# Start order, bias signal, filler products and new step order in a fused three-block layer

## The diff under test

The five transfers that the bias tables need (the bias, its mask, bq, and the key and value biases) are issued ahead of the other constants and have a semaphore of their own; the first exps of batch 0 stand ahead of the exp of the bias table. TensorE no longer waits for the first transfers before its list begins. Filler products on a constant of ones (warm) or on the identity (spare), whose output nothing reads, stand at several places of the head and the tail. The transposes of u and of u2 signal after each half. All ORDER, HEAD and TAIL lists are new; the maximum over zn (zmx) is one turn later, with a wait in zn. The core of the diff:

```diff
 ORDER_PE = (
-    "k0> w10> ... U> sc0 kv0 va0 sc1 q va1 sc2 den va2 ut ms0 num ms1 "
-    "lo v01 z01 wo2 wo01 v2 q0 xt h0 q1 u2t ").split()
+    "va1> sc2> den> va2> num> ms0> ut> ms1> lo> v01> z01> wo01> wo2> v2> q0> xt> q1> h0> u2t> k0> w10> w11> w12> w13> w14> "
+    "w15> k1> w2a> w2b> w2c> ktr> g0> g1> U> sc0 kv0 va0 sc1 q ").split()
 ORDER_ACT = (
-    "ek0 ek1 l2> eq sq0 sq1 lm0 xn lm1 db zl X xo zab0 zab1 zex zln vc xn2 hl0 hl1 hl2 ep hl3 em hs0 hl4 hl5 hs1 hn hs2 ktm "
-    "eg0 eg1 ").split()
+    "ktm>> eg0>> eg1>> ek0> ek1> eq> l2>> sq0> db> sq1> lm0> xn> lm1> zl> X> xo> zab0> zab1> zex> zln> vc> xn2> hl0> hl1> "
+    "ep> hl2> hl3> hl4> hs0> hl5> hs1> em> hs2> hn> ").split()
 ORDER_DVE = (
-    "qt1> kt0> nm0> lk1> lk2> kt1> add> sta3> S at0 zn egc> ekv0 ekv1 at1 sta1 at2 u tq ow0 rec ex ow1 og y x1 sta2 u2 scan "
-    "zmx dec sta0 lk0 qt0 ").split()
+    "qt0> lk1> sta0> kt0> kt1> qt1> lk2> zmx> nm0> add> sta3> S at0 zn ekv0 ekv1 at1 sta1 egc> at2 tq u rec ex ow0 ow1 og y "
+    "x1 sta2 u2 scan dec lk0 ").split()
...
 HEAD_PE = (
-    "kv0.0 gk1_turn q.0 den.0 num.0 xt.0 h0.0 kv0.1 q.1 den.1 ut.0 num.1 lo.0 v01.0 z01.0 v2.0 q0.0 xt.1 h0.1 q1.0 k0.0 "
...
+    "warm12 kv0.0 warm6 q.0 warm3 den.0 num.0 xt.0 gk1_turn warm8 h0.0 warm13 kv0.1 warm4 q.1 warm3 den.1 num.1 ut.0 lo.0 "
+    "z01.0 xt.1 h0.1 v01.0 v2.0 q0.0 k0.0 q1.0 k1.0 g0.0 ktr.0 g1.0 U.0 sc0.0 kv0.2 va0.0 sc1.0 ut.1 va1.0 sc2.0 lo.1 va2.0 "
...
 TAIL_PE = (
...
+    "w15.13 k1.14 w2a.13 w2b.13 w2c.13 ktr.14 g0.14 g1.14 U.14 sc0.14 "
+    "spare6 va0.14 sc1.14 spare3 va1.14 sc2.14 ut.15 va2.14 lo.15 ms0.14 z01.15 ms1.14 v01.15 v2.15 q0.15 q1.15 k0.15 "
...
 HEAD_ACT = (
-    "ew_exp ek0.0 ek1.0 gk1_keep eq.0 db.0 xo.0 hn.0 ...
+    "ek0.0 ek1.0 ew_exp eq.0 consts db.0 xo.0 hn.0 ek0.1 ek1.1 eq.1 db.1 gk1_keep xo.1 xn.0 ...
...
-        N_FIRST, N_CONST, N_LATE, N_W, N_FFN = 3, 10, 11, 12, 7
+        N_FIRST, N_BIAS, N_CONST, N_LATE, N_W, N_FFN = 3, 5, 5, 11, 12, 7
...
-            const(bq[:, 0:1], A["bq"])
+            bias(raw_m.rearrange("p (a b) -> p a b", a=2), A["w_biasT"].rearrange("(a p) b -> p a b", p=P))
+            bias(raw_mask, A["maskT"].rearrange("(a p) b -> p a b", p=P))
+            bias(bq[:, 0:1], A["bq"])
             for r in range(2):
...
+                bias(kvb[C * r:C * r + C, :], A["w_kv"][C:C + 1, :].rearrange("a (e d) -> d (a e)", e=2), slow=True)
...
-            pe.wait_ge(first_ready, 16 * N_FIRST)
             pe.wait_ge(prep_dve, 1)
+
+            def first_in():
+                pe.wait_ge(first_ready, 16 * N_FIRST)
...
-                mm(MX[0:C, L:L + 4], ident[:, 0:C], ident[:, 0:4], start=True, stop=True, skip_group_check=True)
+                mm(MX[0:C, L:L + 4], ones[:, 0:C], ones[:, 0:4], start=True, stop=True, skip_group_check=True)
...
-            def turned(src, o):
+            def turned(src, o, sem_done):
                 for c in range(KC):
                     for t, (t0, n) in enumerate(TILE):
                         last = nc.tensor.transpose(o[c][:, t0:t0 + n], src[0:n, t, c * P:(c + 1) * P], ident[0:n, 0:n])
-                return last
+                    last.then_inc(sem_done, 1)
...
+            def warm(n):
+                ob = ones[:].bitcast(BF16)[:, 0:P]
+
+                def do():
+                    for _ in range(n):
+                        mm(PS[5][:], ob, ob.unsqueeze(1).to_broadcast([P, 4, P]), start=True, stop=True)
+                return do
...
+            def spare(n):
+                def do():
+                    pe.wait_ge(hn_ready, B)
+                    busy(n)()
+                return do
...
             def ew_exp():
-                act.wait_ge(const_ready, 16 * N_CONST)
+                act.wait_ge(bias_ready, 16 * N_BIAS)
...
             def xn(w, bk, j, q, s):
-                act.wait_ge(ut_done, j + 1)
                 for c in range(KC):
+                    act.wait_ge(ut_done, j * KC + c + 1)
...
             def ew_mask():
+                dve.wait_ge(bias_ready, 16 * N_BIAS)
+                tt(raw_m, raw_m, raw_mask.rearrange("p a b -> p (a b)"), ALU.mult).then_inc(prep_dve, 1)
+
+            def ident_cast():
                 dve.wait_ge(const_ready, 16 * N_CONST)
                 v.tensor_copy(identb[:], ident[:])
-                tt(raw_m, raw_m, raw_mask.rearrange("p a b -> p (a b)"), ALU.mult).then_inc(prep_dve, 1)
...
             def zn(w, bk, j, q, s):
                 dve.wait_ge(r3_ready, j + 1)
+                dve.wait_ge(zmx_ready, j + 1)
```

More of the change, by code:

```diff
@@ L54 @@
 ORDER_PE = (
-    "k0> w10> w11> w12> w13> w14> w15> k1> w2a> w2b> w2c> ktr> g0> g1> U> sc0 kv0 va0 sc1 q va1 sc2 den va2 ut ms0 num ms1 "
-    "lo v01 z01 wo2 wo01 v2 q0 xt h0 q1 u2t ").split()
+    "va1> sc2> den> va2> num> ms0> ut> ms1> lo> v01> z01> wo01> wo2> v2> q0> xt> q1> h0> u2t> k0> w10> w11> w12> w13> w14> "
+    "w15> k1> w2a> w2b> w2c> ktr> g0> g1> U> sc0 kv0 va0 sc1 q ").split()
 ORDER_ACT = (
-    "ek0 ek1 l2> eq sq0 sq1 lm0 xn lm1 db zl X xo zab0 zab1 zex zln vc xn2 hl0 hl1 hl2 ep hl3 em hs0 hl4 hl5 hs1 hn hs2 ktm "
@@ L63 @@
+    "x1 sta2 u2 scan dec lk0 ").split()
 ORDER_POOL = (
-    "r2> xh> r0> hg> xb> r3> r1 ").split()
+    "r0>> hg>> r3>> r1> r2> xh> xb> ").split()
 HEAD_PE = (
[4 rows of a table removed]
-    "q0.2 xt.3 h0.3 q1.2 u2t.1 ").split()
-TAIL_PE = (
[4 rows of a table removed]
-    "up_turn w2a.15 w2b.15 w2c.15 busy25 ").split()
-HEAD_ACT = (
[4 rows of a table removed]
-    "ep.2 hl3.1 em.2 hs0.1 hl4.1 hl5.1 hs1.1 hn.3 hs2.1 ktm.2 eg0.2 eg1.2 ").split()
-TAIL_ACT = (
-    "xn.15 sq0.14 l2.14 zl.15 sq1.14 lm0.14 zab0.15 lm1.14 zab1.15 X.14 zex.15 zln.15 vc.15 ep.15 em.15 eg0.15 ktm.15 "
-    "eg1.15 xn2.14 hl0.14 hl1.14 hl2.14 l2.15 sq0.15 hs0.14 hl3.14 sq1.15 lm0.15 hl4.14 hl5.14 lm1.15 X.15 hs1.14 hs2.14 "
-    "xn2.15 hl0.15 hl1.15 hl2.15 hl3.15 hl4.15 hs0.15 hl5.15 hs1.15 hs2.15 ").split()
@@ L87 @@
-HEAD_DVE = (
[4 rows of a table removed]
-    "lk0.1 qt0.2 ").split()
-TAIL_DVE = (
[4 rows of a table removed]
-    "zmx.14 lk2.15 up_keep add.15 sta3.15 zn.15 zmx.15 ").split()
[3 rows of a table added]
+    "w15.0 h0.2 w2a.0 w2b.0 w2c.0 ktr.1 g0.1 g1.1 U.1 sc0.1 kv0.3 va0.1 sc1.1 q.3 ").split()
+TAIL_PE = (
[5 rows of a table added]
+    "w13.15 w14.15 w15.15 w2a.15 w2b.15 w2c.15 up_turn busy25 ").split()
+HEAD_ACT = (
+    "ek0.0 ek1.0 ew_exp eq.0 consts db.0 xo.0 hn.0 ek0.1 ek1.1 eq.1 db.1 gk1_keep xo.1 xn.0 zl.0 zab0.0 zab1.0 zex.0 zln.0 "
+    "vc.0 hn.1 ep.0 em.0 eg0.0 ktm.0 eg1.0 ek0.2 xn.1 l2.0 ek1.2 zl.1 sq0.0 sq1.0 lm0.0 zab0.1 lm1.0 zab1.1 X.0 zex.1 zln.1 "
+    "vc.1 eq.2 ep.1 xo.2 db.2 xn2.0 hl0.0 hl1.0 hl2.0 hs0.0 hl3.0 hl4.0 em.1 hl5.0 hs1.0 hs2.0 hn.2 ").split()
@@ L99 @@
+TAIL_ACT = (
[4 rows of a table added]
+    "hl5.14 hs1.14 hs2.14 xn2.15 hl0.15 hl1.15 hs0.15 hl2.15 hl3.15 hl4.15 hl5.15 hs1.15 hs2.15 ").split()
+HEAD_DVE = (
[4 rows of a table added]
+    "lk0.1 ").split()
+TAIL_DVE = (
[4 rows of a table added]
+    "lk0.15 lk1.15 zn.14 lk2.15 zmx.14 add.15 sta3.15 up_keep zn.15 zmx.15 ").split()
 HEAD_POOL = (
-    "r0.0 hg.0 r1.0 r0.1 hg.1 xb.0 r1.1 r2.0 xh.0 r0.2 hg.2 xb.1 r3.0 r1.2 ").split()
+    "r0.0 hg.0 r1.0 r0.1 hg.1 xb.0 r1.1 r2.0 xh.0 xb.1 ").split()
 TAIL_POOL = (
-    "r2.13 xh.13 r0.15 hg.15 r3.13 r1.15 xb.14 xb.15 r2.14 xh.14 r2.15 r3.14 xh.15 r3.15 ").split()
+    "r0.14 hg.14 r3.12 r1.14 xb.14 r2.13 xh.13 r0.15 hg.15 r3.13 r1.15 r2.14 xh.14 r2.15 r3.14 xb.15 xh.15 r3.15 ").split()
@@ L281, in fusion_layer @@
         PS += [PM[:, 0:512], PM[:, 512:1024]]
+        bias_ready = sem("bias_ready")
         const_ready = sem("const_ready")
@@ L477, in const, with bias @@
                 sp.dma_start(dst, src).then_inc(const_ready, 16)
+            def bias(dst, src, slow=False):
+                sp.dma_start(dst, src, allow_slow_non_contiguous=slow).then_inc(bias_ready, 16)
             def late(dst, src, slow=False):
@@ L586, in gk1_turn, with const_in @@
                 last.then_inc(prep_pe, 1)
+            def const_in():
+                pe.wait_ge(const_ready, 16 * N_CONST)
             def ew_in():
@@ L697, in ut @@
                 pe.wait_ge(h2_ready, j + 1)
-                turned(w.u, bk).then_inc(ut_done, 1)
+                turned(w.u, bk, ut_done)
             def by_feature(m, W, b, sem_done, waits):
@@ L805, in u2t @@
                 pe.wait_ge(u2_ready, j + 1)
-                turned(w.u2, bk).then_inc(u2t_done, 1)
+                turned(w.u2, bk, u2t_done)
             def w1(m):
@@ L859, in busy_0 @@
                 return do
-            alone = {"h0.0": late_in, "v01.0": weights_in, "gk1_turn": gk1_turn, "den.0": ew_in, "ut.0": gk1_in,
-                     "gate_turn": up_turn(qb, 7), "down_turn": down_turn, "up_turn": up_turn(qu, 12)}
+            def warm(n):
[4 more added lines that the diff above has]
+                return do
+            alone = {"kv0.0": first_in, "h0.0": late_in, "xt.0": const_in, "v01.0": weights_in, "gk1_turn": gk1_turn, "den.0": ew_in, "ut.0": gk1_in,
```

(23 more changed lines are left out.)

## The program it belongs to

```python
def _L0_tok_ref(x, ...):
    q, k, v = proj(Wq_w, Wq_b), proj(Wk_w, Wk_b), proj(Wv_w, Wv_b)
    ew = jnp.exp(w_bias * local_mask)
    ek = jnp.exp(k)
    num = jnp.einsum('ts,nsd->ntd', ew, ek * v)
    den = jnp.einsum('ts,nsd->ntd', ew, ek)
    y = jax.nn.sigmoid(q) * num / den
    h = y @ out_w + out_b + _flatten(x)
    return layernorm(h) * ln_g + ln_b

def _L0_attn_ref(x, ...):
    xn = _layernorm(x, ln1_w, ln1_b)
    q, k, v, g = xn @ Wq, xn @ Wk, xn @ Wv, xn @ Wg
    gk = jax.nn.log_sigmoid(xn @ Wgk1 @ Wgk2 + bgk2) / GLN
    o = _gla_scan(q, k, v, gk)
    x = x + (_rmsnorm(o, rms_w) * (g * jax.nn.sigmoid(g))) @ Wo
    xn2 = _layernorm(x, ln2_w, ln2_b)
    h = jax.nn.leaky_relu(xn2 @ W1 + b1, 0.01)
    return x + (h * h) @ W2 + b2

def reference(x, txt, ...):
    h = _L0_tok_ref(x, ...)
    h = jnp.concatenate([h, txt], axis=1)
    h = h + _L0_attn_ref(_layernorm(h), ...)
    return h + _L0_ffn_ref(_layernorm(h), ...)   # fake-quantized gate, up and down
```

## Baseline

| what | value |
|---|---|
| time, median of 3 runs | 920.41 us (918.61 to 920.63) |
| the profiled execution: own time, span | 920.06 us, 918.3 us |
| busy share of the span: TensorE, VectorE, ScalarE, GpSimd | 92%, 73%, 52%, 27% |
| matmuls, weight loads | 5273, 5273 |
| chain that ended last: TensorE, VectorE, ScalarE, issue | 73%, 12%, 6%, 6% |

### One profiled run, no edit

One profiled execution on the slowest core, in us unless ns is written; L12 is line 12 of the kernel. 1 busy time (PEld: TensorE's weight loads), 2 busy tenths in 40 slices (PEclk: granted clock), 3 DMA queues, 4 the chain that ended last, 5 costly groups with the idle time before them and its releaser, 6 DMA issues.

```text
span 918.3 us, 15575 instructions
## 1 busy us (share of the span) xinstructions
PE 848.8 (92%) x5273; PEld 593.7 (65%) x5273; DVE 669.5 (73%) x1687; ACT 475.5 (52%) x896; POOL 248.7 (27%) x221
## 2 busy tenths in 40 slices
PE   4689999999999999999999999999998999888896
PEld 3467777777767677776767676767675675444454
DVE  2458586868686868676767777676767885999798
ACT  2245363636363636363636354545453433998782
POOL 2221212121212121222222131313122110776054
PEclk9799999999999999999999999999997999999899
DMA  5200000000000000000000000000030000000033
GB/s 147 82 13 16 1 16 2 15 2 15 0 15 0 15 0 15 0 15 0 15 0 15 0 15 0 15 0 3 0 104 1 1 1 1 1 0 0 1 105 134
DMA packets 17990, 17.89 MB, mean 19 GB/s; under 512 B 3832, under 2 KB 15400, under 8 KB 17960
## 3 DMA queue, kind: packets, MB, share of 16 engines
q1 hardware_dynamic: 17960, 17.50, 6.2%
HBM read 12.04 MB, written 5.46 MB: 19 GB/s over the span
## 4 chain that ended last, share of the span: by engine, by line
PE 73%; DVE 12%; issue 6%; ACT 6%; SPq 1%; POOL 1%; DVEq 1%; ACTq 0%; DMA 0%; POOLq 0%
PE bank L825 14%; PE bank L814 12%; PE bank L706 9%; PE bank L733 9%; PE bank L660 7%; PE bank L685 3%; PE bank L692 2%; PE bank L801 2%; DVE arena L1461 2%; PE bank L772 2%; PE bank L786 2%; ACT wts L1116 1%; PE bank L852 1%; PE bank L722 1%; PE bank L714 1%
## 5 line engine op out<-in xcount | busy, mean ns | idle before, releaser
L1557 POOL TENSOR_TENSOR arena<-arena,poolc 128x3 f32<-128x3 f32 (+1 forms) x48 | 47.3, 985 | 423.9 <-DVE arena L1239 423.9
L825 PE MATMUL bank<-wts,arena 128*128 128x256 f32 (+1 forms) x576 | 127.3, 379 | 0.0
L706 PE MATMUL bank<-arena,wts 128*128 128x333 f32 x384 | 120.9, 445 | 0.3 <-DVE arena L1309 0.3
L825 PEld LDWEIGHTS bank<-wts,arena 128*128 128x128 f32 (+1 forms) x576 | 101.2, 176 | 24.0
L814 PE MATMUL bank<-arena,wts 128*128 128x333 f32 x384 | 112.9, 448 | 1.2 <-ACT arena L1061 0.2
L814 PEld LDWEIGHTS bank<-arena,wts 128*128 128x128 f32 x384 | 71.2, 189 | 40.6 <-ACT arena L1061 8.8
L1392 DVE TENSOR_TENSOR h<-bank,arena 128x256 f32 (+3 forms) x48 | 17.3, 416 | 104.5 <-PE bank L825 104.5
L733 PE MATMUL bank<-wts,arena 128*128 128x256 f32 x384 | 91.4, 387 | 1.1 <-ACT arena L1000 1.1
L706 PEld LDWEIGHTS bank<-arena,wts 128*128 128x128 f32 x384 | 70.3, 190 | 26.1 <-DVE arena L1309 1.1
L733 PEld LDWEIGHTS bank<-wts,arena 128*128 128x128 f32 x384 | 70.5, 190 | 24.8 <-issue 8.1
L1068 ACT ACTIVATE arena<-bank,b1c 128x333 f32<-128x333 f32 x96 | 50.1, 537 | 45.1 <-PE bank L814 45.1
(11 more groups left out here) (199 smaller groups left out, 1696.2 us busy)
## 6 DMA issues: line engine op xcount, KB each, us to landing
arena<-in_x SPq DMA_DIRECT2D x16, 256.0 KB, 2.6
out<-wts SPq DMA_DIRECT2D x16, 256.0 KB
wts<-in_W SPq DMA_DIRECT2D x2, 768.0 KB, 5.3
arena<-in_txt SPq DMA_DIRECT2D x16, 77.0 KB
out<-wts SPq DMA_DIRECT2D x16, 77.0 KB
arena<-in_w_down SPq DMA_DIRECT2D x1, 704.0 KB, 5.2
arena<-in_w_gate SPq DMA_DIRECT2D x1, 640.0 KB, 4.2
arena<-in_w_up SPq DMA_DIRECT2D x1, 640.0 KB, 6.3
```

The lines of the kernel that those rows point to most:

```text
L706: last = mm(bk[b][:, 0:T], W[:, k, m * P:(m + 1) * P], w.xn[:, k, 0:T], start=(k == 0), stop=(k == KC - 1))
L825: last = mm(bk[2 - t][0:n, 0:D], w.hid[:, k, t0:t0 + n], W2[:, k, :], start=(k == 0), stop=(k == MC - 1), skip_group_check=True)
L1557: g.tensor_tensor(w.rs[:, 0, 0:n], w.pw[:, 0, 0:n], poolc[:, 0:n], ALU.pow).then_inc(sem_r, 1)
```

## Forecast, written ahead of the run

The prediction took TensorE as not full in the first 60 us and almost full from 62 to 690 us. Head 11, loop 1 and tail 3 us off 920.4 gave 905.4; it expected 905.5, 8 times in 10 between 898.5 and 913.

## On the chip

The changed kernel takes 905.98 us (median of 4 runs, 904.12 to 908.52) against 919.57 us (median of 4 runs). So the comparison of the two traces shows some 2.6 us more than the medians.

What follows compares the result with a forecast made beforehand.

Steps and rivals of the forecast that it cites:

- Early start, 4 us: Head: only five bias transfers gate the first exps, so batch 0's q starts near 9 us, not 13.14; 4 us gained.
- Full clock in the head, 8 us: Head: fillers keep the full clock; two dens, h0, kv and two q products shrink by about 8 us, overlaps taken off.
- Loop, net 1 us: Loop, 12 batches: moving egc gains about 4.5 us at q; a new wait for xn gives 3.5 us back.
- The 923 us feared for a loop with little slack: Loop: dependencies under 0.5 us of slack might cost 1.5 us a batch, 18 us over 12; chance of slower 0.05.
- Tail, 3 us: Tail: waits such as 1.73 us are now filled, which keeps the clock up; about 3 us gained.

## Afterwards

### Why the prediction was right in its sum, and where its terms were off

The main cause of the 13.6 us is the head, the work ahead of batch 0's first scores. These start at 52.77 us instead of 61.65 in the two profiled executions, 8.9 of the 16.2 us between their spans. On the mean of three traces with the head of before (61.65, 59.96, 61.53) and of two with the changed one (52.77, 55.29) it is 7.0 us. Runs show two things that make it. The first exps no longer wait for tables that they do not need: this part alone, put into the kernel before, took 3.4 us off (915.98 against 919.34). And the fillers raise TensorE's clock: with 41 of the head's 49 the kernel took 904.63 us (903.72 to 905.15), with none 907.67 (907.11 to 908.93), 3.0 us more. In the profiled pair the tail gives 3.3 us and the loop with the batches beside it 2.9. The head's other new orders, the split transposes and the later maximum had no run of their own.

- **Early start, 4 us: right.** The first exps of batch 0 waited for ten tables, and only five matter to the chain. After the change VectorE begins on those five at 7.87 us, where the tenth landed at 9.78 before, and q moved from 13.14 to 9.29 us. The kernel before already issued these five ahead of the other five (the mask, the last of them, at 5.55 us, landing 2.5 us later). So the gain comes from no longer waiting for the rest and from taking the exps of k first, and not from the order of the transfers.

- **Full clock in the head, 8 us: mis-sized, the one large miss.** The step was that fillers keep the full clock, so that two dens, h0, kv and two q products shrink, and the chain with them. Its listed terms add up to 7.5 us, from which overlaps were still to be taken, so 8 was too much already by its own figures. The products did shrink: up to batch 0's scores the work's own products were busy 38.0 us without the head's fillers and 30.7 with them. But the scores moved only from 56.85 us to 52.77 and 55.29 in two executions, 1.6 to 4.1 us, and the time by 1.7 us with all fillers (the ranges overlap) or 3.0 us with 41 of them. Three things took the rest. First, in two of three executions the clock fell during batch 0's den and num all the same: they took 5.38 us, at a granted clock of 0.52 to 0.54 between 11 and 14 us, against 5.48 without fillers. Secondly, in the third they took 3.69 us, and that did not bring h0 forward by as much: a ScalarE step (xo), whose output TensorE transposes ahead of h0, waited for later tables until 18.20 us, so h0 started at 20.16 us although its operand was ready at 18.83. The prediction had set this wait at nothing; it had looked at the weights, landed by 29 us, only. Thirdly, fillers stand in TensorE's list ahead of real work: eight of them held h0 for 1.0 us after its operand was ready in one execution, and for 3.2 us in another, where they met a half clock. What the fillers give lies from h0 to batch 1's num (den and num 6.53 us without, 3.72 with).

- **Loop, net 1 us: right in kind, low in size.** The prediction set a gain at q, from moving the VectorE step egc back (0.38 us a batch), against a new wait of TensorE's step lo for xn, which needs the transposes of u (0.3 us). q's wait fell by 0.4 us; lo's new wait is at most 0.2 us, and 0.9 us in all between 100 and 640 us. That the transposes now signal after each half may be why; no run tried it alone. The 12 batches became 2.25 us shorter. What the prediction did not see is that egc can only move if eq moves too. On ScalarE the step l2, which needs egc, stood ahead of eq, which TensorE's den needs. With egc moved alone the kernel before took 950.57 us, 31 us more; with the pair moved 916.45 us, 3 to 4 us less than before. The 923 us feared for a loop with little slack is this kind of loss.

- **Tail, 3 us: right in size, with a part of it from elsewhere.** Batch 14's scores to the maximum fell from 77.44 to 74.18 us. The prediction gave all of it to fillers in TensorE's waits. Without the nine fillers the stretch takes 76.09 us, so 1.9 us come from them; the other 1.4 us come from the new order, which had no term. The kernel without the nine took 911.05 us, 5.1 us more than with them; why the head of its profiled execution was slower too is not shown.

- **The feed-forward part** became 1.2 us shorter in the profiled pair without any edit in it. Over eight traces it takes 145.4 to 145.5 us five times and 146.4 to 146.6 us three times, with the old orders and with the new. So this 1.2 us belongs to the execution, not to the change.

The sum held because errors offset each other: the head gave 2 us less than forecast in the profiled pair and 4 less on the mean of the traces, the loop and its neighbours 2 us more. That 905.5 met 905.98 so closely is luck; that the head would be the largest part, ahead of the tail and the loop, is not.

### What to carry to other kernels

Move a step on one engine only after following who waits for it through the other engines' lists: 0.4 us gained at one wait cost 2.3 us a batch (47.53 us against 45.24) until the step behind it was reordered too. Filler products pay where TensorE would otherwise go to half clock ahead of a chain, but they stand in the same queue as the work: they should end before the operand arrives, at half clock as well (no run here tried a smaller number at one place, only none). Gate the first chain on what it needs alone: q's 4 us were still 4.2 us at the scores when this was done by itself. Then look for the next group of transfers: here a ScalarE step (xo), and with it h0, waited for one until 18 us.

### What was not expected of the hardware

Where the clock falls differs between executions of the same instructions. Batch 0's den and num took 5.38 us in two executions (granted clock 0.54 and 0.52 from 11 to 14 us) and 3.69 in a third (1.00) whose program is the same up to there; the eight fillers behind them took 1.90 us in one and 2.93 in another. In the two where the clock fell TensorE had been idle for 1.35 and 1.15 us ahead of q, in the third for 0.57 us, as its first twelve fillers took 5.17 us instead of 4.40 and 4.34. Three executions do not show that this is the cause. The Trainium skill, "TensorE: Matmul & The Clock Gate", section "What's actually happening", says that the default state is throttled and activity releases it. The start agrees: the k and v products of batch 0 took 2.08 us before and 1.16 us behind twelve fillers. Yet in the kernel before, those slow products stand in a stretch whose granted clock is printed as 1.00 (4 to 7 us), and so does batch 0's den of 3.77 us (15 to 19 us), where a den at the full clock took 1.92. So early on the durations tell the clock and the column does not.
